# All three tables of step orders of a fused decoder layer replaced by newly searched ones

## The diff under test

Only the three tables of text differ; the steps, their instructions, waits and buffers are the same. Within a chunk the steps of one engine come in another order, and some steps pass over the border between two turns, so that a table begins and ends at another step: down1 and B_row3 of TensorE pass from the end of one turn to the beginning of the next, cw7, cw8, gu8 and gu10 of GpSimd pass from tail to the end of back, up_u5 of VectorE does the same, and the write of C to DRAM (C_out) is issued at the end of the turn before. In the search that made the new tables, a hole of some length between two instructions of TensorE carried a charge of its own.

The order of the steady turns for TensorE, GpSimd and the DMA queue (the rest of the diff is of the same kind):

```diff
 
 ORDER_TEXT = {
     "pe": (
-        "scan.B_row4 back.q0 scan.y_sum2 scan.y_sum3 back.score0 scan.B_row5 back.score1 back.v1 "
-        "back.score2 scan.y_sum4 scan.y_sum5 back.turn0 back.score3 back.mix0 scan.B_row6 scan.y_sum6 "
-        "back.turn1 back.score4 scan.y_sum7 scan.y_sum8 scan.B_row7 back.turn2 back.mix1 scan.y_sum9 "
-        "back.score5 back.turn3 back.mix2 scan.B_row8 front.xp0 scan.y_sum10 back.score6 front.less0 "
-        "scan.y_sum11 scan.B_row9 front.less1 back.turn4 scan.y_sum12 back.mix3 back.score7 "
-        "back.turn5 scan.B_row10 back.aout0 back.mix4 scan.y_sum13 back.turn6 back.mix5 scan.y_sum14 "
-        "back.turn7 back.mix6 scan.B_row11 back.mix7 scan.y_sum15 back.aout1 back.x2T0 scan.B_row12 "
-        "scan.y_sum18 front.gate1 scan.y_sum19 back.x2T1 scan.B_row13 back.route0 front.dt0 front.dt1 "
-        "back.up_g0 back.up_g1 scan.B_row14 back.up_u0 back.up_g2 back.up_u1 scan.y_sum22 back.cwT0 "
-        "back.up_g3 scan.y_sum23 back.up_u2 back.up_u3 back.up_g4 back.up_u4 scan.y_sum26 "
-        "scan.B_row15 back.up_g5 back.up_u5 back.up_g6 back.up_g7 back.up_u6 back.up_g8 back.up_u7 "
-        "back.up_g9 scan.y_sum27 front.B_row0 back.up_u8 back.up_g10 head.xnT0 back.up_u9 "
-        "scan.y_sum28 head.xnT1 back.up_u10 back.up_g11 scan.y_sum29 front.B_row1 back.up_u11 "
-        "head.hid0 scan.y_sum30 scan.y_sum31 back.up_g12 scan.k0 head.hid1 front.B_row2 scan.v0 "
-        "scan.mout0 scan.mout1 head.gate0 back.down0 scan.x1T0 scan.x1T1 front.B_row3 back.down1"),
+        "scan.B_row3 tail.down1 back.q0 scan.B_row4 scan.y_sum2 scan.y_sum3 back.v1 back.score0 "
+        "scan.B_row5 back.score1 scan.y_sum4 back.score2 back.turn0 scan.y_sum5 back.score3 "
+        "scan.y_sum6 scan.B_row6 scan.y_sum7 back.turn1 back.mix0 back.score4 scan.y_sum8 scan.B_row7 "
+        "back.turn2 back.mix1 back.score5 scan.y_sum9 back.turn3 back.mix2 scan.B_row8 front.xp0 "
+        "scan.y_sum10 back.score6 front.less0 scan.y_sum11 scan.B_row9 front.less1 back.turn4 "
+        "scan.y_sum12 back.mix3 back.score7 back.turn5 scan.B_row10 back.aout0 back.mix4 scan.y_sum13 "
+        "back.turn6 back.mix5 scan.y_sum14 back.turn7 back.mix6 scan.B_row11 back.mix7 scan.y_sum15 "
+        "back.aout1 back.x2T0 scan.B_row12 front.gate1 scan.y_sum18 scan.y_sum19 back.x2T1 "
+        "scan.B_row13 back.route0 front.dt0 front.dt1 back.up_g0 back.up_g1 back.up_u0 back.up_g2 "
+        "back.up_u1 scan.y_sum22 scan.B_row14 back.cwT0 back.up_g3 back.up_u2 back.up_u3 back.up_g4 "
+        "scan.B_row15 back.up_u4 scan.y_sum23 back.up_g5 scan.y_sum26 back.up_u5 back.up_g6 "
+        "back.up_g7 back.up_u6 back.up_u7 back.up_g8 scan.y_sum27 back.up_g9 front.B_row0 back.up_u8 "
+        "head.xnT0 back.up_g10 back.up_u9 back.up_g11 head.xnT1 scan.y_sum28 back.up_u10 front.B_row1 "
+        "scan.y_sum29 head.hid0 scan.y_sum30 back.up_u11 scan.y_sum31 back.up_g12 front.B_row2 "
...
+        "back.up_g5 back.up_u5 scan.drive15"),
     "pool": (
-        "tail.gu8 tail.cw7 tail.cw8 tail.gu10 tail.gu12 tail.cw9 tail.cw10 back.stats0 back.stats1 "
-        "scan.prod0 tail.stats4 scan.prod1 back.k0 tail.stats5 scan.prod2 back.scale0 scan.prod3 "
-        "back.scale1 scan.prod4 back.scale2 back.scale3 back.add_bo0 scan.prod5 scan.prod6 "
-        "back.scale4 scan.add_out_b0 scan.prod7 back.scale5 scan.prod8 back.scale6 back.stats2 "
-        "back.scale7 scan.prod9 scan.prod10 back.stats3 scan.prod11 scan.prod12 back.r_rank0 back.gu1 "
-        "scan.prod13 back.cw0 back.cw1 back.gu2 back.gu4 back.cw2 head.mean0 back.cw3 scan.prod14 "
-        "back.cw4 back.cw5 scan.prod15 back.cw6 back.gu7"),
+        "tail.gu12 tail.cw9 tail.cw10 back.stats0 back.stats1 scan.prod0 tail.stats4 scan.prod1 "
+        "back.k0 tail.stats5 scan.prod2 back.scale0 scan.prod3 back.scale1 scan.prod4 back.scale2 "
+        "back.scale3 scan.prod5 scan.prod6 scan.add_out_b0 back.add_bo0 back.scale4 scan.prod7 "
+        "back.scale5 scan.prod8 back.scale6 back.stats2 back.scale7 scan.prod9 scan.prod10 "
+        "back.stats3 scan.prod11 scan.prod12 back.r_rank0 back.gu1 scan.prod13 back.cw0 back.cw1 "
+        "back.gu2 back.gu4 back.cw2 head.mean0 back.cw3 scan.prod14 back.cw4 back.cw5 scan.prod15 "
+        "back.cw6 back.gu7 back.gu8 back.cw7 back.cw8 back.gu10"),
     "sp": (
-        "scan.C_out0 back.C12 back.C10 back.C13 tail.cw_out0 tail.cw_in0 back.C14 tail.cw_in1 scan.C0 "
-        "tail.cw_in2 tail.cw_in3 scan.C1 back.C15 tail.cw_in4 tail.cw_in5 tail.cw_in6 tail.cw_in7 "
-        "tail.cw_in8 tail.cw_in9 tail.cw_in10 scan.C2 scan.C4 scan.C3 scan.C5 scan.C8 scan.C6 scan.C7 "
-        "head.x_in0 tail.out0 scan.xb_in0 scan.C11 scan.C9"),
+        "back.C11 back.C12 back.C13 tail.cw_out0 tail.cw_in0 back.C14 tail.cw_in1 tail.cw_in2 scan.C0 "
+        "tail.cw_in3 scan.C1 back.C15 tail.cw_in4 tail.cw_in5 tail.cw_in6 scan.C2 tail.cw_in7 "
+        "tail.cw_in8 scan.C3 tail.cw_in9 tail.cw_in10 scan.C4 scan.C6 scan.C5 scan.C8 scan.xb_in0 "
+        "scan.C7 front.C_out0 scan.C10 head.x_in0 scan.C9 tail.out0"),
 }
```

More of the change, by code:

```diff
@@ L144 @@
     "pe": (
[15 rows of a table removed]
-    "act": (
[16 rows of a table removed]
-    "dve": (
[12 rows of a table removed]
-    "pool": (
[7 rows of a table removed]
+        "scan.B_row3 tail.down1 back.q0 scan.B_row4 scan.y_sum2 scan.y_sum3 back.v1 back.score0 "
[12 more added lines that the diff above has]
+        "scan.y_sum29 head.hid0 scan.y_sum30 back.up_u11 scan.y_sum31 back.up_g12 front.B_row2 "
+        "scan.k0 head.hid1 scan.v0 scan.mout0 scan.mout1 head.gate0 back.down0 scan.x1T0 scan.x1T1"),
+    "act": (
[16 rows of a table added]
+    "dve": (
[12 rows of a table added]
+    "pool": (
[7 rows of a table added]
     "sp": (
[4 rows of a table removed]
[4 rows of a table added]
 }
@@ L207 @@
     "pe": (
[15 rows of a table removed]
-    "act": (
[16 rows of a table removed]
-    "dve": (
[12 rows of a table removed]
-    "pool": (
[7 rows of a table removed]
[15 rows of a table added]
+    "act": (
[16 rows of a table added]
+    "dve": (
+        "tail.up_g6 tail.up_g7 tail.up_u6 back.scan15 scan.drive0 tail.up_g8 tail.up_g9 scan.scan0 "
+        "front.taps0 tail.up_u9 tail.up_g10 tail.up_g11 scan.drive1 scan.scan1 back.gated0 "
+        "front.silu0 tail.up_u11 back.gated1 tail.up_g12 scan.gated_h0 back.stats0 back.stats1 "
+        "scan.drive2 scan.scan2 scan.drive3 scan.scan3 tail.stats4 tail.stats5 scan.drive4 scan.scan4 "
+        "back.score0 scan.drive5 back.score1 front.taps1 back.sum0 back.score2 scan.scan5 back.sum1 "
+        "front.silu1 back.score3 scan.drive6 front.delta0 back.sum2 scan.scan6 back.score4 "
+        "scan.drive7 back.sum3 scan.scan7 back.score5 scan.drive8 back.sum4 scan.scan8 back.score6 "
+        "scan.drive9 back.sum5 back.score7 scan.scan9 back.sum6 back.stats2 scan.drive10 back.sum7 "
+        "scan.scan10 front.taps2 scan.drive11 scan.scan11 back.stats3 scan.drive12 scan.scan12 "
+        "scan.gated_h1 back.route0 scan.drive13 scan.scan13 back.r_rank0 back.up_g0 back.up_g1 "
+        "back.r_cw0 back.up_u0 scan.drive14 front.taps3 back.up_g2 back.up_g3 scan.scan14 back.up_u3 "
+        "back.up_g4 scan.drive15 back.up_g5 back.up_u5"),
+    "pool": (
[7 rows of a table added]
     "sp": (
[4 rows of a table removed]
[4 rows of a table added]
 }
```

## What the kernel has to compute

```python
# state-space block (256 inner channels, 16 states), a scan over 64 tokens
xn = x * rsqrt(mean(x * x) + EPS) * norm_scale
hidden, gate = split(xn @ in_w + in_b)
h = silu(conv4(hidden) + conv_b)
ts, Bm, Cm = split(h @ xproj_w)
delta = softplus(ts @ dt_w + dt_b)
state = exp(A * delta) * state + delta * Bm * h
y = (sum_n(state * Cm) + D * h) * silu(gate)
x1 = layernorm(x + y @ out_w + out_b)
# cross-attention, 16 heads of 8 channels, keys and values from ctx
x2 = layernorm(x1 + softmax(q @ k.T / sqrt(8)) @ v @ Wo.T + bo)
# 8 experts of width 176, 2 chosen per token, and a shared one
cw = normalised top-2 of softmax(x2 @ w_router.T)
out = layernorm(x2 + sum_e(cw[e] * (silu(x2 @ wg[e]) * (x2 @ wu[e])) @ wd[e]) + shared(x2))
```

## Where the time went without the edit

| what | value |
|---|---|
| median of 3 runs | 1905.76 us (1903.91 to 1905.77) |
| profiled execution, its own time | 1902.33 us |
| its span in the trace | 1900.3 us |
| TensorE matmuls (PE), busy | 1669.8 us, 88% of the span |
| GpSimd (POOL), busy | 1552.0 us, 82% |
| VectorE (DVE), busy | 1499.7 us, 79% |
| ScalarE (ACT), busy | 1422.8 us, 75% |
| DMA, mean | 74 GB/s |
| mean granted TensorE clock | 0.953 of full speed |

### One profiled run, no edit

The page is one execution under the profiler, slowest core; times in us unless marked ns, Lnnn a source line. Parts: engine busy times, 40 slices in busy tenths (PEclk is TensorE's granted clock), DMA queues, the critical chain, the costliest instruction groups (busy, mean ns, idle before and its releaser), DMA issues. The chain is left out here.

```text
span 1900.3 us, 25565 instructions
## 1 busy us (share of the span) xinstructions
PE 1669.8 (88%) x6943; PEld 956.7 (50%) x7046; DVE 1499.7 (79%) x1890; ACT 1422.8 (75%) x4402; POOL 1552.0 (82%) x1284
## 2 busy tenths in 40 slices
PE   4578999999899999989999998999999899998876
PEld 1234454656545465644546555454656445464544
DVE  4888889788888878888887888889788898877322
ACT  5469787786978778697877869787786978766361
POOL 0568988889898888989888898988889898888734
PEclk7779999999999999999999999999999999999988
DMA  3212222123222212322221232222123222231202
GB/s 113 61 51 79 89 62 83 52 74 106 74 89 63 79 55 74 106 73 90 64 80 52 74 106 73 89 62 84 51 74 106 73 90 59 76 88 51 57 8 65
DMA packets 125918, 140.43 MB, mean 74 GB/s; under 512 B 44048, under 2 KB 69456, under 8 KB 125776
## 3 DMA queue, kind: packets, MB, share of 16 engines
q1 hardware_dynamic: 125776, 138.79, 24.1%
HBM read 133.77 MB, written 4.98 MB: 73 GB/s over the span
## 5 line engine op out<-in xcount | busy, mean ns | idle before, releaser
L1172 POOL TENSOR_TENSOR prod<-state,c_rep 128x1024 f32<-128x1024 f32 x256 | 604.9, 2365 | 43.9 <-DVE state L1035 21.0
L1035 DVE TENSOR_TENSOR_SCAN state<-decay,p_drive 128x1024 f32<-128x1024 f32 x256 | 584.7, 2284 | 28.1 <-ACT decay L772 17.0
L630 PE MATMUL p_y<-prod,ident 128*128 128x512 f32 x768 | 394.4, 612 | 9.8 <-POOL prod L1177 6.7
L772 ACT ACTIVATE decay<-delta,a_neg 128x504 f32<-128x504 f32 x512 | 355.2, 718 | 44.1 <-DVE state L1035 40.8
L1025 DVE TENSOR_TENSOR p_drive<-u,p_drive 128x1024 f32<-128x1024 f32 x256 | 312.6, 1221 | 57.1 <-PE p_drive L618 50.6
L904 ACT ACTIVATE ex<-p_ring,nmax 128x64 f32<-128x64 f32 x1024 | 306.4, 342 | 4.8 <-DVE nmax L1087 3.2
L904 ACT ACTIVATION_READ_ACCUMULATOR ex<-p_ring,nmax 128x1 f32 x1024 | 240.0, 236 | 0.0
L730 PE MATMUL p_ring<-x2T,wg 128*128 128x512 f32 x416 | 232.5, 660 | 1.5 <-DVE km L1146 0.8
L730 PE MATMUL p_ring<-x2T,wu 128*128 128x512 f32 x384 | 200.7, 613 | 25.6 <-DVE km L1146 22.0
L630 PEld LDWEIGHTS p_y<-prod,ident 128*128 128x128 f32 x768 | 142.7, 195 | 143.7 <-issue 120.9
L1225 POOL TENSOR_TENSOR ex<-ex,rden 128x512 f32<-128x512 f32 x128 | 146.9, 1148 | 74.1 <-DVE rden L1091 73.5
(11 more groups left out here) (141 smaller groups left out, 3072.1 us busy)
## 6 DMA issues: line engine op xcount, KB each, us to landing
c_rep<-c_rows SPq DMA_DIRECT2D x256, 256.0 KB, 3.6
cwr<-cw_rows SPq DMA_DIRECT2D x64, 256.0 KB, 3.3
ctxT<-in_ctx_t SPq DMA_DIRECT2D x32, 256.0 KB, 6.6
cwr<-cw_rows SPq DMA_DIRECT2D x32, 224.0 KB, 2.9
cwr<-cw_rows SPq DMA_DIRECT2D x32, 192.0 KB, 2.6
cwr<-cw_rows SPq DMA_DIRECT2D x32, 160.0 KB, 3.2
xf<-in_x SPq DMA_DIRECT2D x16, 256.0 KB, 5.6
xb<-in_x SPq DMA_DIRECT2D x16, 256.0 KB, 6.2
```

The costliest lines, as they stand in the source:

```text
L630: pe.matmul(p_y[1 - first][:], ident[:], prod[:, slot_of(c, n), 1 - first, :], start=False, stop=n == STATE - 1, skip_group_check=True).th ...
L772: act.activation(decay[:, n % 2, j, :].rearrange("p (b t) -> p b t", t=SEQ)[:, :, 1:], delta[:, c.parity, j, :].rearrange("p (b t) -> p b ...
L1035: dve.tensor_tensor_scan(state[:, slot_of(c, n), :, :].rearrange("p j t -> p (j t)"), decay[:, n % 2, :, :].rearrange("p j t -> p (j t)"), ...
L1172: pool.tensor_tensor(mine, state[:, slot_of(c, n), :, :], c_rep[:, n % C_SLOTS, :].unsqueeze(1).to_broadcast([128, HALVES, T]), ALU.mult). ...
```

## Timing with the edit

About level: a run takes 0.29% less time than it did.

| what | before | after |
|---|---|---|
| median | 1905.76 us (1903.91 to 1906.62, 8 runs) | 1898.34 us (1898.08 to 1902.41, 8 runs) |
| ratio | 1 | 0.9971, 95% interval 0.9962 to 0.998 |
| profiled execution, its own time | 1902.33 us | 1898.37 us |
| span in the trace | 1900.3 us | 1896.3 us |
| mean granted TensorE clock | 0.953 | 0.952 |

The kernel became faster, by 7.4 us in the medians and by 5.5 us in the ratio (0.0029 of 1905.76). Timed a second time, beside new runs of the kernel before, the same kernel took 1896.17 us, ratio 0.996 (0.9947 to 0.9974).

What follows compares the result with a forecast made beforehand. No single engine was taken to set the pace in steady turns. Of 22 us of TensorE clock loss over 13 turns, 12 us were credited, filling and draining unchanged, giving 1894 us, between 1866 and 1918 us.

Steps and rivals of the forecast that it cites:

- all of its 12 us: Steady turns: credited gain, a little over half of the 22 us that TensorE would get back over 13 turns.
- the order closes the hole ahead of the fall of the clock and gets 1.7 us a turn back: TensorE in steady turns: closing the hole ahead of the clock drop returns 1.7 us a turn, 22 us over 13 turns.
- a fall costs TensorE some 1.7 us, and a little over half of that reaches the time: TensorE: about 3.4 us at 1.2 GHz loses some 1.7 us of work; part turns into waiting elsewhere, 12 us credited.
- any other gain in a steady turn: Steady turns: instructions stay, so only TensorE's 16 us idle in 200 and its clock loss can move; only the clock credited.
- filling and draining are left as they are: Both ends of the kernel: no gain credited, since the chain through the last chunk keeps its steps.
- The other side: Steady turns: idle time of about 9 us grows by a tenth, clock drop stays, about 1917 us; slower given 0.30.

Runs made afterwards that it cites:

- the draining table alone: The kernel before with only the change's draining table (turns from 15 on), other turns as before: 1902.69 us, ratio 0.9985.
- the steady and the draining table: The kernel before with the change's tables for turns from 2 on, the turns up to 1 as before: 1898.33 us, ratio 0.9967.
- the filling table alone: The kernel before with only the change's filling table (turns up to 1), other turns as before: 1906.37 us, ratio 1.0.
- the steady table alone: The kernel before with only the change's steady table (turns 2 to 14), other turns as before: 1906.29 us, ratio 0.9998.

## Review

### Why the prediction had the direction right and the reason wrong

**The main cause.** The gain comes with the draining table, and in full with the steady and the draining table together. With the draining table alone the kernel took 1902.69 us (ratio 0.9985, 2.9 us less than the kernel before); with the steady and the draining table 1898.33 us (0.9967, 6.3 us less by the ratio), which is the whole change within its interval (0.9971, and 0.996 when timed again), though the intervals of these two ratios, 0.9976 to 0.9993 and 0.9955 to 0.998, meet; with the filling table alone 1906.37 us (1.0), and with the steady table alone 1906.29 us (0.9998). In the profiles, the time from the first scan of chunk 13 to the end is 456.6 and 457.0 us with the old steady and draining tables and 451.2 to 453.9 us with both new ones, about 4.2 us less in the mean. Ten steady turns take 1108.8 to 1109.4 us with the old table in three profiles and 1106.2 to 1109.1 us with the new one in four, 1.8 us less in the mean. Only a part of this is traced to a wait: 1.2 us ahead of the last chunk's last product.

The forecast put all of its 12 us on TensorE's clock in the steady turns. The sign came out right by luck, since the gain has, in the main, another source.

**Said: the order closes the hole ahead of the fall of the clock and gets 1.7 us a turn back. This step failed.** The hole is 0.83 us before and 0.82 us after; TensorE's clock falls 13 times between 300 and 1640 us in both profiles, and is at 1.2 GHz for 64.9 us of that before and 61.4 us after (64.9 us again in a second profile after). Nor can the clock be the main source of the gain: among executions with the same mean granted clock, 0.953 or 0.954, 19 of the kernel before took 1900.88 to 1907.47 us and five of the kernel after 1896.17 to 1899.26 us. The new order shortened other holes, two of 1.7 us to 0.6 and 1.5 us. Those had no fall behind them, and the trace of the kernel before had it: 3.31 us busy of 5 from 765 us and 3.75 us from 700 us, both emptier than the 3.84 us ahead of the fall, and a clock of 1.00 in and behind them. One emptier stretch was read as the reason because it stood next to the fall. When a matmul was put into that hole, the kernel took 1893.31 us (ratio 0.9932): 2 of the 13 falls went and 11 stayed, the one from 525 us behind the same 4.74 us busy of 5 as a turn that had none.

**Said: a fall costs TensorE some 1.7 us, and a little over half of that reaches the time. The size was about right, the share too small.** In the kernel with the hole filled, a turn without a fall took 108.70 us, with one of 3.4 us 110.0 us, with one of 6.8 us 111.7 us: 1.3 and 3.0 us. At half the clock TensorE loses 1.7 and 3.4 us, so three quarters or more of it reached the turn, though TensorE is busy only nine tenths of it. The room in the clock is there, about 2 us a turn, and the change did not take it.

**Put at nothing: any other gain in a steady turn. Nearly so.** Turns with the same fall took 110.02 us before and 109.93 us after. Even this 0.1 us is not shown to be the order's: with the new steady table alone such turns took 110.05 to 110.21 us, and with the old one, in three profiles, 110.00 to 110.33 us. The 1.8 us in ten turns are in part the length of the falls, 6.8 us in five of the ten turns before and in four or five after, which also differs between executions of one kernel: the kernel before alone was timed between 1902.19 and 1909.2 us.

**Said: filling and draining are left as they are. Wrong for the draining.** The chain through the last chunk keeps its steps but not its waits. The last product of the last chunk (prod15) stands in GpSimd's order behind multiplications by the experts' weights (cw2 to cw5, L1250 before and L1249 after), which need rows from the DMA queue. GpSimd's timeline of the kernel before, from the product ahead of it (the rows of cw2, cw3 and two gate steps left out); in brackets the idle time before an instruction and what ended it:

```profile
1761.59 2.35 POOL L1172 TENSOR_TENSOR prod<-state,c_rep 128x1024 f32<-128x1024 f32 x1
...
1769.02 1.27 POOL L1250 TENSOR_TENSOR km<-km,cwr 128x512 f32<-128x512 f32 x1
1771.78 1.27 POOL L1250 TENSOR_TENSOR km<-km,cwr 128x512 f32<-128x512 f32 x1 [1.49 <-DMA cwr<-cw_rows]
1773.00 2.35 POOL L1172 TENSOR_TENSOR prod<-state,c_rep 128x1024 f32<-128x1024 f32 x1
```

The kernel after:

```profile
1758.16 2.35 POOL L1171 TENSOR_TENSOR prod<-state,c_rep 128x1024 f32<-128x1024 f32 x1
...
1765.77 2.60 POOL L1249 TENSOR_TENSOR km<-km,cwr 128x512 f32<-128x512 f32 x2
1768.32 2.36 POOL L1171 TENSOR_TENSOR prod<-state,c_rep 128x1024 f32<-128x1024 f32 x1
```

GpSimd's order is the same here. In the DMA queue's old draining table the rows for cw5 stand behind the last rows of C (C15), in the new one ahead of them. The DMA queue's timeline shows it: eight loads of rows ahead of the last rows of C before the change, ten after it, of which the ninth and tenth are those for cw5. Before:

```profile
1754.28 11.69 SPq L595 DMA_DIRECT2D cwr<-cw_rows  x8
1766.01 0.67 SPq L584 DMA_DIRECT2D c_rep<-c_rows  x1
```

After:

```profile
1750.44 14.04 SPq L594 DMA_DIRECT2D cwr<-cw_rows  x10
1764.52 0.58 SPq L583 DMA_DIRECT2D c_rep<-c_rows  x1
```

The chain of work that ended last (start, length) ran over that load before:

```profile
1767.21 4.43 DMA cwr<-cw_rows
...
1771.81 1.24 POOL km L1250
```

After, it runs over the last rows of C instead, which land 0.4 us ahead of the product:

```profile
1764.52 3.46 DMA c_rep<-c_rows
...
1768.36 1.79 POOL prod L1171
```

The wait of 1.49 us is gone: from product 14 to product 15 it takes 11.4 to 11.5 us in the three profiles with the old draining table, 10.1 to 10.4 us in four with the new one, and 10.8 us in the kernel with the hole filled. That the queue's order alone does it is read from these orders; no run changed it by itself. The Trainium skill says, under "Engine vs sequencer instructions" of "PSUM — Partial Sum Buffer", that the queues of ScalarE, VectorE and GpSimd are strictly first in, first out; the trace agrees, since the 1.49 us that one multiplication waited held up the product behind it, which began as that multiplication ended.

A larger piece of the same kind gave nothing in this pair of profiles. The new draining table puts product 12 ahead of the router's ranking on GpSimd, and TensorE's sum 19 ahead of the first two expert matmuls; product 12 starts 79.5 us after the chunk's first scan, before 82.9 us. But product 13 starts at 87.9 us, before 88.1: the step ahead of it waited 2.38 us for the expert gates from ScalarE. In the other profiles product 13 starts at 85.9 to 88.6 us with the new draining table and at 89.7 and 90.9 us with the old one, but the clock was low there for up to 6.8 us with the new and for 13.7 us with the old.

**What stays open.** The one piece that was traced, 1.2 us at the last product, is a fifth of the 5.5 us. What more the end of the kernel gains lies ahead of that product: from the first scan of chunk 13 to it, the profiles take 329.3 to 332.5 us with the old draining table, 328.3 us with the new one alone and 325.4 to 326.2 us with both new tables, and behind it 127.3 to 127.9 us in six of seven profiles. In the last chunk's turn the clock was low for 6.8 to 13.7 us with the old draining table and for 0 to 6.8 us with the new one, so a part of the difference between these profiles may be the clock's; one or two profiles of each kernel can't tell. And the change put the charge on the holes and a new search into the tables at once; what the charge did by itself was not tried.

**The other side.** The way to a slower kernel, idle time growing by a tenth of 9 us a turn, did not come: the turns are no longer than before (110.02 and 109.93 us). Single waits of the other engines did grow (ScalarE for the layer norm's shift from 30.9 to 52.6 us in 1400 us), but others shrank (VectorE for the layer norm's statistics from 59.8 to 41.8 us).

### What to carry to other kernels

Before crediting a change with the clock that an idle stretch seems to cost, look for stretches as idle in the same turn behind which the clock does not fall; if there are some, the idle time is not the whole reason, and its price must not go into the sum. And compare executions that had the same mean clock: a gain that is still there (1896 to 1899 us against 1901 to 1907 us here) can't come from the clock alone. A change to several tables at once is priced table by table, and the ends of a pipeline are not to be set at zero: in the profiles the stretch from chunk 13 to the end gave 4.2 us here, ten steady turns 1.8 us. Parts timed alone can hide a gain at the borders between them (ratio 0.9998 for the steady table alone, 0.9985 for the draining table alone, 0.9967 for both), so time pairs too.

### What the runs showed of the hardware that was not expected

TensorE's granted clock fell to 1.2 GHz for 3.4 or 6.8 us once in each steady turn, before the change and after it, 80.0 to 82.3 us behind the chunk's first scan each time: there the engine had just run the second transpose of x2 and eight small router matmuls, and was in the matmuls for the step sizes or the first expert matmuls. It fell there even with the hole in that stretch filled and TensorE busy for 4.74 us of the 5 us ahead, and did not fall behind stretches with only 3.31 or 3.43 us busy. Executions of one kernel differ by several us, in part with the clock: 27 runs of the kernel before lay between 1902.19 and 1909.2 us; the three with the lowest mean clock (0.950) took 1906.26 to 1909.2 us, the two with the highest (0.955 and 0.956) 1903.28 and 1902.19 us.
